# Neighbour sums of a graph network moved from running rows on VectorE to one-hot matmuls on TensorE

### What does this kernel compute?

```python
def _gcn_layer(x, src, dst, norm, W, b, n_nodes):
    h = x @ W
    msg = h[src] * norm[:, None]
    out = jax.ops.segment_sum(msg, dst, num_segments=n_nodes)
    return out + b
...
x = _gcn_layer(x_piece, src, dst, norm, W1, b1, n_nodes)
x = jax.nn.gelu(x)
x = _gcn_layer(x, src, dst, norm, W2, b2, n_nodes)
x = jax.nn.gelu(x)
x = _gcn_layer(x, src, dst, norm, W3, b3, n_nodes)
...
e_max = jax.ops.segment_max(e, dst, num_segments=M)
ee = jnp.exp(e - e_max[dst])
...
agg = jax.ops.segment_sum(msg, dst, num_segments=M).reshape(M, HEADS * NUM_EXPERTS) + b_gat
...
hh = jax.nn.gelu(x @ W1[ei] + b1[ei], approximate=False)
out = out + g[..., None] * (hh @ W2[ei] + b2[ei])
```

### What was edited?

The 1564 columns are gone. The sorted edges are taken as 1563 chunks of 128 consecutive edges, 8 chunks to a block: 196 blocks in a ring of three. A list of 293 steps walks through (block, tile of 128 nodes) pairs in order; each step makes a one-hot of 128 edges x 8 chunks x 128 nodes on VectorE, multiplies the block by it on TensorE and adds the result to the tile's row sums in SBUF. The list is made at run time from the edges: every step reads its tile, its slot in the ring and the number of blocks due from a table in SBUF into registers. The node gathers, the stored running rows and the repair are gone; the pairs of tiles are weighed and stored in the last third of the steps, into a second table. SP says which slots are spare and which blocks have landed. In the expert phase the weights are loaded earlier, the scans of attention scores start about three pairs later, and the last of them follow behind the 49 pairs.

```diff
@@ sizes
-LAPS = 24
-LAST = (16, 8, 4)
+CHUNKS_OF_BLOCK = 8
+SLOTS_OF_RING = 3
...
+    NCH = -(-E1 // P)
+    KB, RING = CHUNKS_OF_BLOCK, SLOTS_OF_RING
+    NBK = -(-NCH // KB)
+    STEPS = NBK + NB - 1
@@ on_gpsimd
-                for r in range(S):
-                    pool.wait_ge(s_out[r], chunks_out[r])
-                pool.wait_ge(s_fixd, 1)
-                nc.gpsimd.indirect_dma_start(
-                    out=sums_dram, out_offset=bass.IndirectOffsetOnAxis(ap=fix_at[:, 0:1], axis=0),
-                    in_=run_fixed, in_offset=None, compute_op=ALU.add).then_inc(s_fixout, 16)
-                pool.wait_ge(s_fixout, 16 * (l + 1))
...
-                        nc.gpsimd.indirect_dma_start(
-                            out=acc[:, b * D:(b + 1) * D], out_offset=None, in_=sums_dram,
-                            in_offset=bass.IndirectOffsetOnAxis(ap=take1[:, b:b + 1], axis=0)).then_inc(s_sums[n % 4], 16)
...
+                for b in range(NBK):
+                    if b >= RING:
+                        pool.wait_ge(s_spare, b - RING + 1)
+                    for k in range(chunks_of(b)):
                         nc.gpsimd.indirect_dma_start(
+                            out=edge_rows[:, (b % RING) * KB + k], out_offset=None, in_=source,
+                            in_offset=bass.IndirectOffsetOnAxis(ap=idx[0][:, b * KB + k:b * KB + k + 1], axis=0),
+                        ).then_inc(s_row[b % RING], 16)
@@ on_sync
+                for b in range(NBK):
+                    if b >= RING:
+                        steps = sp.value_load(steps_of[0:1, b - RING:b - RING + 1], min_val=1, max_val=STEPS)
+                        sp.wait_ge(s_mm, steps)
+                        sp.sem_inc(s_spare, 1)
+                    sp.wait_ge(s_row[b % RING], rows_landed(b))
+                    sp.sem_inc(s_block, 1)
@@ on_tensor
+                def step(j):
+                    at = pe.value_load(slot_of[0:1, j:j + 1], min_val=0, max_val=(RING - 1) * KB * D)
+                    blocks = pe.value_load(due_of[0:1, j:j + 1], min_val=1, max_val=NBK)
+                    pe.wait_ge(s_hot, j + 1)
+                    pe.wait_ge(s_block, blocks)
+                    if j >= 2:
+                        pe.wait_ge(s_add, j - 1)
+                    for k in range(KB):
+                        mm = nc.tensor.matmul(ps[:, j % 2, 0:D], hots[:, j % 2, k], work[:, bass.ds(at + k * D, D)],
+                                              start=(k == 0), stop=(k == KB - 1), skip_group_check=True)
+                    mm.then_inc(s_mm, 1)
@@ on_vector
-                        nc.vector.scalar_tensor_tensor(
-                            state[k % HELD], state[(k - 1) % HELD if k else before], keep1[:, c + k:c + k + 1], rows_in[r][:, k],
-                            ALU.mult, ALU.add).then_inc(s_c, 1)
...
+                def hot(j):
+                    tile = dve.value_load(tile_of[0:1, j:j + 1], min_val=max(0, j - NBK + 1), max_val=min(j, NB - 1))
+                    if j >= 2:
+                        dve.wait_ge(s_mm, j - 1)
+                    nc.vector.scalar_tensor_tensor(
+                        hots[:, j % 2], target_of[:, bass.ds(tile * (-KB) + j * KB, KB)].unsqueeze(2).broadcast_to([P, KB, P]),
+                        first_of_tile[:, j:j + 1], node_number.unsqueeze(1).broadcast_to([P, KB, P]),
+                        ALU.add, ALU.is_equal).then_inc(s_hot, 1)
+                    return tile
+
+                def add(j, tile):
+                    dve.wait_ge(s_mm, j + 1)
+                    if j >= 1:
+                        dve.wait_ge(s_add, j)
+                    sums = acc[:, bass.ds(tile * D, D)]
+                    nc.vector.tensor_tensor(sums, ps[:, j % 2, 0:D], sums, ALU.add).then_inc(s_add, 1)
@@ expert phase
-        LAG = 6
...
-            g = LAG * (i + 1)
+            g = (95 + 58 * i + 9) // 10
```

More of the change, by code:

```diff
@@ L55, in build @@
     PAIRS = NB // 2
-    assert 4 * LAPS * U + sum(LAST) == C1 and max(LAST) <= U and len(LAST) <= 4 and 0 < REST1 <= C1
+    assert NCH <= C1 <= NBK * KB and 0 < REST1 <= C1 and NCH * P - E1 < P
     assert E2 == P * COLS2 and COLS2 == 1024
     assert NB % 2 == 0 and N < 1 << SRC_BITS and C1 % SEARCH == 0
-    table = nc.dram_tensor("feature_table", (NB * P, D), F32).ap()
+    tables = [nc.dram_tensor(f"feature_table{j}", (NB * P, D), F32).ap() for j in range(2)]
     gat_table = nc.dram_tensor("attention_table", (NB * P, GW), F32).ap()
@@ L347, in sort_keys_parted @@
                     dve.sem_inc(s_turn, 1)
+                    signalled.append("turn")
                     turned += 1
@@ new lines, in __init__ @@
+                self.keys = held[:, C:2 * C]
+                self.src_i = self.keys.bitcast(I32)
+                self.lo16, self.hi16 = (held[:, j * (C // 2):(j + 1) * (C // 2)].bitcast(BF16) for j in range(2))
+                self.parts = [(spare[:, j * (C // 2):(j + 1) * (C // 2)], ps[:, 6 + j, 0:C // 2]) for j in range(2)]
+                self.turned = ps[:, 4:6].rearrange("p a f -> p (a f)")
+                self.low_keys = spare[:, C:3 * C // 2]
+                self.column, self.firsts = held[:, 0:C], spare[:, 0:C]
@@ L396, in __init__ @@
+                self.dst_i = spare[:, 3 * C // 2:5 * C // 2].bitcast(I32)
+                self.dst_f = spare[:, 5 * C // 2:7 * C // 2]
+                self.pi, self.bits_i = small(1, I32), small(8, I32)
+                self.bits, self.flips = small(8), small(8)
+                self.down, self.up = small(P), small(P)
                 (self.cnt, self.tot, self.incl, self.base, self.first_of, self.has, self.dump, self.t) = (
[L397 to L398 removed]
@@ L399, in __init__ @@
-                self.one = [area(1) for _ in range(12)]
+                    small(NB) for _ in range(8))
+                self.one = [small(1) for _ in range(12)]
+                self.signalled, self.signals_at = [], []
             def begin(self):
@@ L417, in on_tensor @@
             def on_tensor(self, pe):
-                count_hots(pe, P, COLS2 // U, ps[:, 5, 0:NB], self.s_hot, self.s_used, self.s_cnt)
-                turn_whole(pe, self.keys, self.turned, COLS2, self.s_turn, self.s_back)
+                lo, hi = hot_tiles(P)
+                to = ps[:, 5, 0:NB]
+                for h in range(COLS2 // U):
+                    if h == 0:
+                        nc.tensor.matmul(to, ident[:], zeros[:, 0:NB], start=True, stop=False)
+                    pe.wait_ge(self.s_hot, h + 1)
+                    for k in range(U):
+                        mm = nc.tensor.matmul(to, lo[h % 2][:, :, k], hi[h % 2][:, :, k], start=False, stop=False)
+                    mm.then_inc(self.s_used, 1)
+                    if h == COLS2 // U - 1:
+                        nc.tensor.matmul(to, ident[:], zeros[:, 0:NB], start=False, stop=True).then_inc(self.s_cnt, 1)
+                    yield
+                for turned in range(14):
+                    pe.wait_ge(self.s_turn, turned + 1)
+                    for j in range(COLS2 // P):
+                        mm = nc.tensor.transpose(self.turned[:, j * P:(j + 1) * P], self.keys[:, j * P:(j + 1) * P], ident[:])
+                    mm.then_inc(self.s_back, 1)
+                    yield
                 pe.wait_ge(self.s_sh, 1)
                 nc.tensor.matmul(ps[:, 4, 0:1], self.down, self.one[5], start=True, stop=True).then_inc(self.s_shd, 1)
+                yield
                 pe.wait_ge(self.s_sh, 2)
                 nc.tensor.matmul(ps[:, 4, 1:2], self.up, self.one[1], start=True, stop=True).then_inc(self.s_shd, 1)
+                yield
                 pe.wait_ge(self.s_cc, 1)
@@ L554, in build @@
         second = SecondGraph()
+        list_space = work[:, RING * KB * D + KB * P:RING * KB * D + 2 * KB * P]
+        step_number, first_edges = list_space[:, 0:STEPS], list_space[:, STEPS:STEPS + NB]
         CHUNKS = 7
@@ L590, in order_and_normalise @@
             bits, flips, t2 = area(8), area(8), area(2)
-            down, up, heads = area(P), area(P), area(P)
-            cnt, tot, incl, base, begin, has, t, shift = (area(NB) for _ in range(8))
+            up = area(P)
+            cnt, tot, incl, base, begin, t, shift = (area(NB) for _ in range(7))
             wrap = area(P)
-            one = [area(1) for _ in range(11)]
-            prev, cont, nxt, nof, firstf, last, fixable, tt0, tt1, breaks, whole = one
-            assert at[0] <= second.dump_at
+            breaks = area(1)
+            assert at[0] <= P * U // 2 + 6144
             spare = onehot[:].rearrange("p a u m -> p (a u m)")
@@ L610, in order_and_normalise @@
             apart = free[:, o:o + NB]
-            assert o + NB <= CK // 2 <= second.column_at and PADDED // 2 <= COLS2
-            o = second.column_at + COLS2
+            assert o + NB <= CK // 2 and PADDED // 2 <= COLS2
+            o = 2 * COLS2
             number = free[:, o:o + NB].bitcast(I32)
@@ L898, in _ @@
```

(247 more changed lines are left out.)

624 lines of the change are left out of this document (188 added, 436 removed).

### Where does the old version spend its time?

The page is one execution under the profiler, slowest core; times in us unless marked ns, Lnnn a source line. Parts: engine busy times, 40 slices in busy tenths (PEclk is TensorE's granted clock), DMA queues, the critical chain, the costliest instruction groups (busy, mean ns, idle before and its releaser), DMA issues. The chain is left out here.

```text
span 8220.3 us, 49354 instructions
## 1 busy us (share of the span) xinstructions
PE 2188.5 (27%) x10438; PEld 1861.7 (23%) x10438; DVE 3751.1 (46%) x7679; ACT 2000.7 (24%) x3255; POOL 6059.5 (74%) x6351
## 2 busy tenths in 40 slices
PE   1233100000320000000014000000000699999996
PEld 1122000000210000000003000000000588888885
DVE  5777766653443344334334433433343632333246
ACT  1122222222332222222224222222222332222234
POOL 5777777777667777777776777777777777777765
PEclk9999999999965555555557555555555889999998
DMA  5566666666766666666666666666666853333338
GB/s 166 198 207 210 213 208 207 211 209 210 239 205 209 207 209 214 208 207 213 212 214 221 214 209 207 211 213 207 207 214 211 277 153 74 74 75 83 75 84 301
DMA packets 590361, 1579.64 MB, mean 192 GB/s; under 512 B 136936, under 2 KB 377812, under 8 KB 551444
## 3 DMA queue, kind: packets, MB, share of 16 engines
q1 hardware_dynamic: 305460, 890.57, 29.5%
q0 software_dynamic: 283184, 672.35, 28.4%
q10 hardware_dynamic: 1584, 15.48, 0.5%
HBM read 816.96 MB, written 760.96 MB: 192 GB/s over the span
## 5 line engine op out<-in xcount | busy, mean ns | idle before, releaser
L1086 POOL DMA_INDIRECT acc<-feature_table,staged_indices x4608 | 4361.1, 946 | 1466.9 <-issue 1380.5
L1218 DVE SCALAR_TENSOR_TENSOR ps<-ps,keep_within_node,acc 128x256 f32<-128x256 f32 x4692 | 2309.3, 492 | 3099.3 <-DMA acc<-feature_table,staged_indices 2639.1
L1006 ACT COPY acc<-ps 128x1024 f32<-128x1024 f32 x787 | 796.8, 1012 | 3155.2 <-DVE ps L1218 3155.2
L1553 POOL DMA_INDIRECT acc<-attention_table,idx x1024 | 999.2, 976 | 312.0 <-issue 312.0
L1130 PE MATMUL ps<-work,carry_from_partition 128*128 128x256 f32 x4 | 2.4, 715 | 3942.4 <-ACT work L1006 3942.4
L1130 PEld LDWEIGHTS ps<-work,carry_from_partition 128*128 128x128 f32 x4 | 1.0, 310 | 3943.2 <-ACT work L1006 3943.2
L1006 ACT COPY work<-ps 128x1024 f32<-128x1024 f32 x386 | 390.6, 1012 | 1523.2 <-DVE ps L1218 1523.2
L1660 PE MATMUL ps<-work,onehot 128*128 128x256 f32 x3136 | 703.6, 380 | 10.2 <-DMA work<-L_ffn_W_in 10.2
L1649 PE MATMUL ps<-work 128*128 128x256 f32 x3136 | 701.0, 379 | 0.0
L1660 PEld LDWEIGHTS ps<-work,onehot 128*128 128x128 f32 x3136 | 597.3, 191 | 91.9 <-issue 10.3
L1649 PEld LDWEIGHTS ps<-work 128*128 128x128 f32 x3136 | 595.8, 190 | 81.0
(11 more groups left out here) (399 smaller groups left out, 2929.9 us busy)
## 6 DMA issues: line engine op xcount, KB each, us to landing
unning_features_of_edges<-acc SPq DMA_DIRECT2D x195, 2048.0 KB, 7.7
unning_features_of_edges<-work SPq DMA_DIRECT2D x96, 2048.0 KB, 7.8
acc<-feature_table,staged_indices POOLq DMA_INDIRECT x4608, 2.8
expert_rows<-acc SPq DMA_DIRECT2D x196, 256.0 KB, 2.4
onehot<-feature_table SPq DMA_DIRECT2D x147, 256.0 KB, 4.6
feature_table<-acc SPq DMA_DIRECT2D x98, 256.0 KB
work<-expert_rows SPq DMA_DIRECT2D x20, 1024.0 KB, 10.2
acc<-attention_table,idx POOLq DMA_INDIRECT x1024, 2.4
```

The lines of the kernel that those rows point to most:

```text
L1006: nc.scalar.copy(sums_out[slot][:, 4 * j:4 * j + w].rearrange("p c f -> p (c f)"), ps[:, b:b + 2].rearrange("p a f -> p (a f)")[:, 0:w * D ...
L1086: nc.gpsimd.indirect_dma_start(out=rows_in[r][:, k], out_offset=None, in_=table, in_offset=bass.IndirectOffsetOnAxis(ap=staged[:, r, k:k + ...
L1218: nc.vector.scalar_tensor_tensor(state[k % HELD], state[(k - 1) % HELD if k else before], keep1[:, c + k:c + k + 1], rows_in[r][:, k], ALU ...
L1553: nc.gpsimd.indirect_dma_start(out=rows[:, i % 2, c], out_offset=None, in_=gat_table, in_offset=bass.IndirectOffsetOnAxis(ap=idx[1][:, sta ...
```

### How long did it take before?

| | |
|---|---|
| time, median of 3 runs (lowest to highest) | 8223.98 us (8215.23 to 8230.2) |
| the profiled execution's span | 8220.3 us |
| busy: GpSimd (POOL) | 6059.5 us (74%) |
| busy: VectorE (DVE) | 3751.1 us (46%) |
| busy: TensorE (PE) | 2188.5 us (27%) |
| busy: ScalarE (ACT) | 2000.7 us (24%) |
| first gather of a layer, last gather of a layer's columns | 194.7 us, 6389.8 us |
| first gather of the attention rows | 6664.1 us |

### Did it help?

The kernel now needs 12.5% more time.

The changed kernel takes 9249.65 us (median of 4 runs, 9244.41 to 9255.11) against 8224.42 us for the kernel before: a ratio of 1.1251, with a 95% interval of 1.1235 to 1.1267. It is slower by about 1025 us.

What follows compares the result with a forecast made beforehand. GpSimd issuing gathers was taken to bound the layers; 190 us ahead, 3 x 2668 us of layers, 60 us between, 150 us until the attention gathers and 1556 us after sum to 9960 us. Forecast 9950 us, between 9450 and 10500.

Steps and rivals of the forecast that it cites:

- the gathers stay the bound, and cost the same: In the three layers: GpSimd's stream stays, 1563 gathers a layer, one every 1.25 us, 1954 us a layer.
- the work of the steps hides: In each block: some 5 us a step, 1.5 steps against one block of 10 us of gathers, so it hides.
- TensorE's eight products of a step: In each step: eight 128x256 products take 8 x 0.216 = 1.7 us, perhaps twice that at half clock.
- The one-hot: In each step on VectorE: about 1.15 us, half of a 128x2048 operation.
- the parts taken away give back some hundred us: Behind the layers: without 98 node gathers each, two layers give back about 230 us; ahead of attention gathers about 125 us.
- its sum: Whole kernel: 190 us, 3 x 2668, 60 between layers, 150 until the attention gathers and 1556 after: 9960 us.
- the size of one gap: Before every block from a layer's fourth: 13.7 us a block instead of 10.0, so 3.7 us, 193 times a layer.
- The term of 1.0 us for SP's load and hops: In each gap: SP's register load and two semaphore hops, estimated at 1.0 us, shown by no row.
- The 4.0: At each block's end: 4.0 us from the last gather's start to its reader; one place showed 4.2 us.
- The rival: In the layers: SP's waits are met ahead of GpSimd's need, gathers run unbroken, 7818 us; chance of faster 0.06.

### Why the direction was right and the size was wrong

**The main cause.** The kernel became slower because SP, in program order, frees the slot for the next block of gathers only after it has waited for the block just issued to land. So from the fourth block of a layer on GpSimd is never given a slot while it still has gathers to issue, although the ring has three. GpSimd, whose gathers at one per 1.25 us set the time of the three layers, stands still 2.51 us before each of 579 blocks, 1452 us in all. With only the order of SP's work changed, so that a slot is freed one block earlier, the kernel took 7797.42 us instead of 9249.65, 1452 us less. The prediction named this mechanism.

**That the gathers stay the bound, and cost the same: right.** 946 ns and 0.30 us of issue before and after.

**That the work of the steps hides: right, but one of its terms was far too small.** The prediction put TensorE's eight products of a step at 8 x 0.216 = 1.7 us, perhaps twice that. TensorE was busy 4119.4 us with 879 steps, 4.69 us each. A product leaves two records in the trace, 16 to a step (14064 / 879), and the prediction priced it as one; 16 x 0.216 = 3.5 us would be the price at the rate of the prediction's own row. The granted clock in the middle of the layers was 0.80 to 0.82, between its two levels of 1.2 and 2.4 GHz. The one-hot took 1.278 us where 1.15 was reckoned. With 1.5 steps to a block TensorE alone is busy 7.0 us of the 10.0 that a block's gathers need, so the room was much less than the prediction had it. It was enough: with the slots freed ahead, the same steps kept up with gathers that ran unbroken.

**That the parts taken away give back some hundred us: right, a little small.** The prediction took off about 230 us between layers and 125 us ahead of the attention gathers in its words; its sum, with 5922 us from the first to the last gather, takes off more, 273 us in place of the 230. The kernel with the slots freed ahead shows it, since there only these parts differ from the kernel before (times read from the two traces):

| stretch | before | slots freed ahead | difference | reckoned in the sum |
|---|---|---|---|---|
| start to first gather | 194.7 | 190.1 | -5 | -5 |
| first to last gather of the layers | 6195.1 | 5927.7 | -267 | -273 |
| last gather to first attention gather | 274.3 | 128.6 | -146 | -124 |
| from there to the end | 1556.2 | 1546.6 | -10 | 0 |

The sum is -427 us, 8220.3 to 7793.0 us. As the change was written, 1452 us of gaps swallowed it: -427 + 1452 = 1025 us, which is what was measured.

**The step that failed: the size of one gap, through the landing time in it.** The prediction was 9950 us against 9250 measured. It put a block at 7 x 1.25 + 4.0 us to the reader + 1.0 us for SP, 13.7 us, a gap of 3.7. Measured are 12.4 us and 2.5: the last gather's rows are there after about 2.7 us and the next gather starts 3.65 us after the last. 579 gaps x (3.7 - 2.51) are 689 us of the 700 by which 9950 missed 9250. The term of 1.0 us for SP's load and hops was an estimate that no row showed; the runs give 0.95 us from the landing to the next gather, so it was sound. The 4.0 was not. The one reader among the rows of the kernel before started 4.2 us after its gather; the "4.0 in other places" stands in none of them. That row is from the last microseconds of a layer, where the kernel before had stores under way. What the profile says of the DMA there, in the kernel before from 6380 to 6396 us (issues with KB each and median us to landing):

```profile
unning_features_of_edges<-acc SPq DMA_DIRECT2D x1, 2048.0 KB, 7.2
unning_features_of_edges<-acc SPq DMA_DIRECT2D x1, 1024.0 KB, 4.4
acc<-feature_table,idx POOLq DMA_INDIRECT x9, 4.2
```

and in the changed kernel from 3522 to 3535 us:

```profile
work<-feature_table,idx POOLq DMA_INDIRECT x9, 2.7
```

Three MB of stores were issued beside those nine gathers. In the steady middle of a layer the kernel before shows the shorter time too, at the end of a group of 16 (the 35th of the second layer, counting 1.25 us from its first gather at 2316.47 us):

```profile
3015.26 0.95 POOL L1086 DMA_INDIRECT acc<-feature_table,staged_indices  x1 [0.30 <-issue]
...
3018.02 1.02 DVE L1218 SCALAR_TENSOR_TENSOR ps<-ps,keep_within_node,acc 128x256 f32<-128x256 f32 x2 [11.55 <-DMA acc<-feature_table,staged_indices]
```

That is 2.76 us from gather to reader. With it the prediction's own working gives a gap of 7 x 1.25 + 2.76 + 1.0 - 10.0 = 2.51 us and about 9270 us. The profile page of the kernel before has a median of 2.8 us to landing for all 4608 gathers, which said the same. The prediction took its price from an untypical place. The middle of a layer has both prices. Those are the gathers issued from 3000 to 3003 us, just after a store had been issued at 2999.80, and those from 3008 to 3013 us:

```profile
DMA to landing us min/median/max: 5.7/6.6/7.5
...
DMA to landing us min/median/max: 2.7/2.7/2.8
```

The last gathers of a group come late in this cycle, when the stores of the group before are through: from 3013 to 3019 us no plain transfer moved anything. That the stores cause the longer landing is argued from these windows; no run took them away.

The Trainium skill's page "DMA: Bandwidth & Descriptors", section "Anatomy of one DMA — SWDGE (gpsimd) path", gives for a DMA issued by GpSimd a fitted fixed cost of about 2.0 us, most of it the receipt of the last byte. Here a gather occupies GpSimd 0.94 us and lands some 1.8 us after that, 2.7 us in all; no run here shows how much of it is the receipt.

**The rival did not happen.** The prediction's way to end faster had SP's waits met ahead of GpSimd's need, so that the gathers run unbroken, at 7818 us. That is what the kernel does when SP frees each slot one block earlier: 7797.42 us.

### What carries over to other kernels?

A ring of buffers gives lead only if the engine that hands out the slots does not wait for something younger first. Read such a helper's loop as one serial chain: what does it have to see before it can free the next slot, and is that the very thing that the bound engine has just issued? If so, the bound engine runs dry in every round, here for 2.51 us; by the order of the code more slots would not help, though only three were run. When pricing such a wait, take the landing time from the stretch in which the wait will recur, not from a layer's end: with 579 such waits, an error of 1.2 us in one was 689 us in the sum.

### What did the runs show of the hardware?

- A second register load from SBUF on SP, added at 579 places, lengthened GpSimd's waits from 1625.5 to 1964.7 us, 0.59 us each. The Trainium skill's page "DMA: Bandwidth & Descriptors", section "Latency and other measured facts", gives about 600 ns as the floor of `tensor_load`; the load measured here is within 0.01 us of that.
- GpSimd did not start at the moment its rows landed: with a direct wait on the landing, its next gather came 1.03 us after VectorE had started on the same rows. What fills that time was not taken apart.
- Gathers of the same size landed after 2.7 us (median, 3008 to 3013 us of the kernel before) and after 6.6 us just behind an issued store (3000 to 3003 us).
- Adding the wait for landing to the kernel before cost 2.77 us per wait (599 us for 216).
